# 16-head attentions: the softmax division moved from the mixed heads to the probabilities

### What is the reference?

```python
def attention(x, ctx):                       # blocks 1 and 3; x (4, 1024, 256), ctx (4, 64, 256)
    q = split_heads(layernorm(x) @ Wq + bq)  # 16 heads of 16
    k, v = split_heads(ctx @ Wk + bk), split_heads(ctx @ Wv + bv)
    scores = einsum('bhqd,bhkd->bhqk', q, k) / sqrt(16)
    scores = where(causal, -1e30, scores)    # block 1 only
    attn = softmax(scores, axis=-1)
    out = einsum('bhqk,bhkd->bhqd', attn, v)
    return x + merge_heads(out) @ Wo + bo
```

### Which lines change?

The total of a head's probabilities is now made from `p` itself. After the exponential, VectorE sums each token's 64 probabilities of each head (128 x 1024 to 128 x 16) and takes the reciprocal of the 16 totals. GpSimd multiplies `p` by it in place, with the reciprocal broadcast over the 64 keys, before TensorE turns `p`. The matmuls with `own_head` are gone. The mixed heads are finished as they come, and ScalarE copies them from PSUM to `oT`. `p` has three buffers instead of two (in h3 they lie in the space of weights that are no longer read). The mix and what follows it come one step later.

```diff
@@ -494,12 +495,13 @@
         sb, sem = stage_tools(ctx, k, name)
         kT, kbd = sb("kT", [P, DC * B * KEYS]), sb("kbd", [P, B * DC * PAIR])
         v, vbd = sb("v", [P, B * D]), sb("vbd", [P, B * PAIRS * R])
-        strip_mask, own_head = sb("strip_mask", [P, 2]), sb("own_head", [P, R])
+        strip_mask = sb("strip_mask", [P, 2])
...
         h, hT, qT = sb("h", [P, 2 * D]), sb("hT", [P, 2 * D]), sb("qT", [P, 2 * D])
-        p, pT = sb("p", [P, 2 * WIDE]), sb("pT", [P, 2 * WIDE])
-        mx, rs, oT = sb("mx", [P, HEADS]), sb("rs", [P, D]), sb("oT", [P, 2 * D])
+        p, pT = k.sec2[:, 0:3 * WIDE] if quantised else sb("p", [P, 3 * WIDE]), sb("pT", [P, 2 * WIDE])
+        mx, oT = sb("mx", [P, HEADS]), sb("oT", [P, 2 * D])
+        total, rs = sb("total", [P, 2 * HEADS]), sb("rs", [P, 2 * HEADS])
         p_bank, hq_bank, mix_bank, out_bank = ps[4], ps[5], ps[6], ps[7][:, 0:D]
         q_bank = hq_bank[:, D:2 * D]
         flip = Flip(k, sem, "h", hq_bank)
@@ -508,7 +510,8 @@
         q_made, q_set = sem("q_made"), sem("q_set")
         scored, masked, shifted, exped = sem("scored"), sem("masked"), sem("shifted"), sem("exped")
         p_turned, p_copied = sem("p_turned"), sem("p_copied")
-        mixed, rated, scaled = sem("mixed"), sem("rated"), sem("scaled")
+        summed, rated, weighed = sem("summed"), sem("rated"), sem("weighed")
+        mixed, o_copied = sem("mixed"), sem("o_copied")
         projected, biased, added = sem("projected"), sem("biased"), sem("added")
         v4 = vbd[:, :].rearrange("p (b j w) -> p b j w", b=B, j=PAIRS)
         k4 = kbd[:, :].rearrange("p (b c s) -> p b c s", b=B, c=DC)
@@ -516,8 +519,8 @@
         by_head = scores.rearrange("p g (h j) -> p g h j", j=KEYS)
         FIRST = QuantisedProduct.LAG if quantised else 1
         TURN = FIRST + 2
-        SCORE, MIX, OUT = TURN + 1, TURN + 2, TURN + 3
-        KV = DC + 1 + B * DC + B + B + 1
+        SCORE, RATE, MIX, OUT = TURN + 1, TURN + 2, TURN + 3, TURN + 4
+        KV = DC + 1 + B * DC + B + B
         arrival = arrive(k, sb, sem, x) if arrive else None
         product = QuantisedProduct(k, sb, sem, *quantised, hq_bank[:, 0:P], ps[7][:, D:2 * D]) if quantised else None
         v_bank = (ps[2], ps[3], ps[4], ps[7])
@@ -575,28 +578,26 @@
 
                 def turn_p(i):
                     def turn(t, q, _):
-                        pe.wait_ge(exped, t + 1)
+                        pe.wait_ge(weighed, t + 1)
                         at_least(pe, p_copied, t * HALVES + i)
                         for j in range(4):
-                            at = q * WIDE + i * 512 + j * P
+                            at = t % 3 * WIDE + i * 512 + j * P
                             last = nc.tensor.transpose(p_bank[:, j * P:(j + 1) * P], p[:, at:at + P], ident)
                         last.then_inc(p_turned, 1)
                     return turn
 
                 def mix(t, q, _):
                     pe.wait_ge(p_copied, (t + 1) * HALVES)
-                    at_least(pe, scaled, t)
-                    for total in range(2):
-                        for c in range(DC):
-                            for g in range(G):
-                                at = q * WIDE + (g * DC + c) * PAIR
-                                last = nc.tensor.matmul(mix_bank[g * R:(g + 1) * R, total * D + c * P:total * D + (c + 1) * P],
-                                                        own_head[:, :] if total else v4[:, t // TPB, c * G + g, :],
-                                                        pT[:, at:at + P], start=True, stop=True)
+                    at_least(pe, o_copied, t)
+                    for c in range(DC):
+                        for g in range(G):
+                            at = q * WIDE + (g * DC + c) * PAIR
+                            last = nc.tensor.matmul(mix_bank[g * R:(g + 1) * R, c * P:(c + 1) * P], v4[:, t // TPB, c * G + g, :],
+                                                    pT[:, at:at + P], start=True, stop=True)
                     last.then_inc(mixed, 1)
 
                 def project_o(t, q, _):
-                    pe.wait_ge(scaled, t + 1)
+                    pe.wait_ge(o_copied, t + 1)
                     at_least(pe, added, t)
                     if product:
                         at_least(pe, product.added, min(t + OUT - 2, TILES))
@@ -634,7 +635,13 @@
                 def add_bias(t, q, _):
                     pool.wait_ge(applied, t + 1)
                     nc.gpsimd.tensor_tensor(x[:, cols(t)], x[:, cols(t)], bo, ALU.add).then_inc(biased, 1)
-                flat(([(1, product.clip(pool))] if product else []) + [(FIRST, find_factor)]
+
+                def weigh(t, q, _):
+                    pool.wait_ge(rated, t + 1)
+                    mine = p[:, t % 3 * WIDE:(t % 3 + 1) * WIDE].rearrange("p (h j) -> p h j", j=KEYS)
+                    nc.gpsimd.tensor_tensor(mine, mine, rs[:, q * HEADS:(q + 1) * HEADS].unsqueeze(2).to_broadcast([P, HEADS, KEYS]),
+                                            ALU.mult).then_inc(weighed, 1)
+                flat(([(1, product.clip(pool))] if product else []) + [(RATE, weigh), (FIRST, find_factor)]
                      + ([(0, arrival.add(pool))] if arrival else []) + [(TURN, add_bias)])
 
             @block.vector
@@ -668,16 +675,16 @@
                                 v4[:, b, :, :].rearrange("p j (s d) -> p j s d", s=2),
                                 v[:, b * D:(b + 1) * D].rearrange("p (j s d) -> p j s d", s=2, d=HD),
                                 vmask.unsqueeze(1).unsqueeze(3).to_broadcast([P, PAIRS, 2, HD]), ALU.mult).then_inc(kv_set, 1)
-                        nc.vector.tensor_copy(own_head[:, :].rearrange("p (s d) -> p s d", s=2),
-                                              vmask.unsqueeze(2).to_broadcast([P, 2, HD])).then_inc(kv_set, 1)
-
-                def scale_heads(t, q, _):
-                    dve.wait_ge(mixed, t + 1)
-                    at_least(dve, scaled, t)
-                    nc.vector.reciprocal(rs[:, :], mix_bank[:, D:2 * D]).then_inc(rated, 1)
-                    dve.wait_ge(rated, t + 1)
-                    at_least(dve, projected, t - 1)
-                    nc.vector.tensor_tensor(oT[:, q * D:(q + 1) * D], mix_bank[:, 0:D], rs[:, :], ALU.mult).then_inc(scaled, 1)
+
+                def rate(t, q, _):
+
+                    part = slice(q * HEADS, (q + 1) * HEADS)
+                    dve.wait_ge(exped, t + 1)
+                    nc.vector.tensor_reduce(total[:, part], p[:, t % 3 * WIDE:(t % 3 + 1) * WIDE].rearrange("p (h j) -> p h j", j=KEYS),
+                                            AX, ALU.add).then_inc(summed, 1)
+                    dve.wait_ge(summed, t + 1)
+                    at_least(dve, weighed, t - 1)
+                    nc.vector.reciprocal(rs[:, part], total[:, part]).then_inc(rated, 1)
 
                 def shift(t, q, _):
                     dve.wait_ge(scored, t + 1)
@@ -691,9 +698,9 @@
                     nc.vector.tensor_reduce(mx[:, :].rearrange("p (g h) -> p g h", g=G), by_head, AX,
                                             ALU.max).then_inc(shifted, 1)
                     dve.wait_ge(shifted, t * 2 + 1)
-                    at_least(dve, p_turned, (t - 1) * HALVES)
+                    at_least(dve, p_turned, (t - 2) * HALVES)
                     nc.vector.tensor_tensor(
-                        p[:, q * WIDE:(q + 1) * WIDE].rearrange("p (g h j) -> p g h j", g=G, j=KEYS), by_head,
+                        p[:, t % 3 * WIDE:(t % 3 + 1) * WIDE].rearrange("p (g h j) -> p g h j", g=G, j=KEYS), by_head,
                         mx[:, :].rearrange("p (g h) -> p g h", g=G).unsqueeze(3).to_broadcast([P, G, 4, KEYS]),
                         ALU.subtract).then_inc(shifted, 1)
 
@@ -712,7 +719,7 @@
                     nc.vector.tensor_tensor(x[:, cols(t)], out_bank, x[:, cols(t)], ALU.add).then_inc(added, 1)
                 if product:
                     product.find_scale(dve)
-                flat([(OUT, scale_heads), (SCORE, shift), (FIRST, stats)] + ([(0, product.round(dve))] if product else [])
+                flat([(RATE, rate), (SCORE, shift), (FIRST, stats)] + ([(0, product.round(dve))] if product else [])
                      + [(OUT, add)] + ([(2, product.add(dve))] if product else []) + [(0, make_tables)])
 
             @block.scalar
@@ -744,9 +751,14 @@
 
                 def exponential(t, q, _):
                     act.wait_ge(shifted, t * 2 + 2)
-                    at = slice(q * WIDE, (q + 1) * WIDE)
+                    at = slice(t % 3 * WIDE, (t % 3 + 1) * WIDE)
                     nc.scalar.activation(p[:, at], p[:, at], ACT.Exp, scale=HD ** -0.5).then_inc(exped, 1)
-                flat(([(2, product.copy(act))] if product else []) + [(TURN, copy_h), (MIX, copy_p(0))]
+
+                def copy_o(t, q, _):
+                    act.wait_ge(mixed, t + 1)
+                    at_least(act, projected, t - 1)
```

(2 more changed lines are left out.)

### What did one profiled run look like?

One profiled execution on the slowest core, in us unless ns is written; L12 is line 12 of the kernel. 1 busy time (PEld: TensorE's weight loads), 2 busy tenths in 40 slices (PEclk: granted clock), 3 DMA queues, 4 the chain that ended last, 5 costly groups with the idle time before them and its releaser, 6 DMA issues. The chain is left out here.

```text
span 2090.9 us, 34601 instructions
## 1 busy us (share of the span) xinstructions
PE 1809.2 (87%) x11950; PEld 1281.4 (61%) x11962; DVE 1186.7 (57%) x2986; ACT 781.1 (37%) x1625; POOL 910.0 (44%) x1640
## 2 busy tenths in 40 slices
PE   6717999958987599999699979999688879999995
PEld 4404566647776499999588846666577753444442
DVE  6876766029996500000399825667799943444452
ACT  4611222216665322222154433332366623333331
POOL 5722434434444344444288746665333300143335
PEclk9957999979999799999799989999799969999998
DMA  9120322200001488889200000000000000021111
GB/s 314 41 106 21 116 89 105 79 30 25 27 14 50 160 320 319 328 330 328 91 25 27 9 1 1 1 1 1 1 2 2 2 11 21 21 60 32 32 44 38
DMA packets 59033, 168.52 MB, mean 81 GB/s; under 512 B 11181, under 2 KB 37293, under 8 KB 46125
## 3 DMA queue, kind: packets, MB, share of 16 engines
q0 software_dynamic: 18048, 100.42, 13.1%
q1 hardware_dynamic: 40814, 65.90, 9.9%
HBM read 144.27 MB, written 22.02 MB: 80 GB/s over the span
## 5 line engine op out<-in xcount | busy, mean ns | idle before, releaser
L1795 DVE COPY e_res<-banks 128x256 f32<-128x256 f32 x39 | 16.6, 425 | 271.6 <-PE banks L1757 271.6
L1749 PEld LDWEIGHTS banks<-e_rowsT,e_w 128*128 128x128 f32 x1248 | 147.8, 195 | 6.6 <-DMA e_w<-in_w2b 4.7
L1749 PE MATMUL banks<-e_rowsT,e_w 128*128 128x128 f32 x1248 | 148.1, 278 | 4.3 <-DMA e_w<-in_w2b 4.3
L1757 PE MATMUL banks<-e_w,e_hid 128*128 128x256 f32 x624 | 147.4, 379 | 0.0
L1344 PE MATMUL banks<-ae_w,ae_hid 128*128 128x256 f32 x512 | 123.9, 385 | 0.0
L1334 PE MATMUL banks<-ae_rowsT,ae_w 128*128 128x512 f32 x256 | 121.8, 604 | 1.0 <-ACT ae_rowsT L1251 1.0
L2126 PE MATMUL banks<-sec 128*128 128x512 f32 x256 | 120.5, 603 | 1.9 <-ACT sec L2088 1.9
L1757 PEld LDWEIGHTS banks<-e_w,e_hid 128*128 128x128 f32 x624 | 112.6, 190 | 12.1
L677 DVE RECIPROCAL h_rs<-banks 128x256 f32<-128x256 f32 x64 | 112.0, 1750 | 8.6 <-PE banks L593 8.6
L1784 ACT ACTIVATE e_hid<-banks 128x512 f32<-128x512 f32 x78 | 46.6, 597 | 172.3 <-PE banks L1749 172.3
L1344 PEld LDWEIGHTS banks<-ae_w,ae_hid 128*128 128x128 f32 x512 | 93.5, 190 | 22.5 <-issue 12.3
(11 more groups left out here) (454 smaller groups left out, 4572.5 us busy)
## 6 DMA issues: line engine op xcount, KB each, us to landing
e_w<-in_w1b POOLq DMA_DIRECT2D x39, 1024.0 KB, 5.5
e_w<-in_w2b POOLq DMA_DIRECT2D x39, 1024.0 KB, 7.5
ae_w<-in_w1a SPq DMA_DIRECT2D x8, 1024.0 KB, 4.9
ae_w<-in_w2a SPq DMA_DIRECT2D x8, 1024.0 KB, 7.6
h_got<-expert_results SPq DMA_DIRECT2D x64, 128.0 KB, 2.0
ge_spread<-gates SPq DMA_DIRECT2D x16, 512.0 KB, 6.5
x<-in_x SPq DMA_DIRECT2D x8, 512.0 KB, 6.2
normed_rows<-rows SPq DMA_DIRECT2D x8, 512.0 KB
```

Source lines behind the costliest of these rows:

```text
L1749: last = nc.tensor.matmul(ps[1 + (t * BLOCKS + j) % 3][:, f % PER * P:(f % PER + 1) * P], w1s[:, at:at + P], rowsT[:, q * D + c * P:q * D ...
L1757: last = nc.tensor.matmul(ps[4 + q][:, 0:D], hid[:, f * P:(f + 1) * P], w2s[:, at:at + D], start=(f == 0), stop=(f == FC - 1))
```

### How long did it take before?

| what | value |
|---|---|
| time, median of 3 runs | 2084.68 us (2084.65 to 2088.16) |
| time of the profiled execution, and its span | 2092.57 us, 2090.9 us |
| busy over the span | TensorE 87%, VectorE 57%, GpSimd 44%, ScalarE 37% |
| first and last reciprocal of totals (L677) | 476.1 us, 1690.7 us |
| such reciprocals in 500 to 600 us (h1) | 18 |
| two of them that follow each other in h3 start at | 1554.96 us, 1560.98 us |
| granted TensorE clock, 500 to 600 and 1560 to 1660 us | 1.00, 1.00 |

### What happened to the run time?

Run time went down by 1.3%.

The changed kernel took 2063.86 us (median of 6 runs, 2053.34 to 2076.34) beside 2088.22 us for the kernel before in the same comparison: a ratio of 0.987, with a 95% interval of 0.984 to 0.990. The profiled execution took 2067.18 us, with a span of 2065.5 us.

The account below looks back on a forecast made before the run. The prediction took VectorE to set the pace before, with GpSimd about as full in the first stage after. Gains of 10 and 20 us less 4 us for fill and drain made 26 us: 2059 us, between 2045 and 2074 us.

Parts of the forecast that it names:

- VectorE sets the pace: Where the change acts, VectorE bounds the kernel: busy 98 of 100 us in both 16-head stages.
- the 0.75 us that it was to lose: VectorE time freed per tile: reciprocal 1.75 and multiply 0.43 us removed, sum 1.22 and reciprocal about 0.2 us added.
- The first stage gets about as full on GpSimd as on VectorE: First 16-head stage: GpSimd needs 4.75 us a tile, over 5 us with gaps and slowing; a tile takes about 5.2 us.
- 2.35 us for 1,024: Forecast time of GpSimd's product over 1,024 columns, from 0.73 and 1.27 us for 256 and 512 columns.
- The prediction's 5.5 and 5.2 us: Forecast time of a first-stage tile before and after the change, 0.3 us less.
- the wait that the prediction named in passing: First stage: VectorE must wait about 0.2 us for the exponential before it can sum.
- VectorE and TensorE stay in front in the second stage, about 5.4 us: Second 16-head stage: GpSimd has 2.1 us a tile, so VectorE and TensorE lead; a tile falls 0.65 us from 6.03.
- The 4 us more for filling and draining: Sum and weighing on the last tile's path add about 2 us a stage, 4 us back in all.
- the three terms: Parts of the forecast gain: 10 us in the first stage, 20 us in the second, minus 4 us for fill and drain.
- 10 us for the first stage: First 16-head stage, 32 tiles: 0.3 us less a tile, 10 us in all.
- 20 us for the second: Second 16-head stage, 32 tiles: 0.65 us less a tile, 20 us in all.
- 26 us: Forecast gain of the whole kernel: 10 + 20 - 4 us.

### Why was the prediction right, and where its sum was off?

**The main cause.** VectorE set the pace of both 16-head stages, and the change takes about 0.76 us a tile from it: a reciprocal of 256 columns (1.75 us) and a multiply (0.43 us) give way to a sum (1.22 us) and a reciprocal of 16 numbers (0.25 us), and the row maximum is 0.05 us shorter. A steady tile went from 5.39 to 4.97 us in the first stage and from 6.03 to 5.26 us in the second, and the two stages became 36.2 us shorter. With the totals put back on TensorE 30.6 us of that remained. With the totals taken off TensorE in the kernel before, and VectorE's work kept, no steady tile changed and the time stayed (ratio 1.000, 0.997 to 1.003). The third buffer for `p` and the later mix weren't tried alone; in the kernel before VectorE was idle for under 2 us of 100, about 0.1 us a tile, and more room to wait in could not have given back more than that.

**"VectorE sets the pace" was right**, and so was the 0.75 us that it was to lose. VectorE was busy 98 of 100 us in both stages, and when TensorE fell from 89.8 to 82.0 us without it, nothing came of it. In the second stage the whole 0.77 us arrived.

**"The first stage gets about as full on GpSimd as on VectorE" was wrong.** The prediction drew a line through GpSimd's instructions of 256 and 512 columns (0.73 and 1.27 us) to 2.35 us for 1,024. It called them products, but both rows are adds of two full operands. The product with the broadcast operand took 1.90 us. GpSimd was busy 82 of 100 us, and with the weighing left out altogether a tile took the same. A tile became 0.42 us shorter and not 0.3. (The prediction's 5.5 and 5.2 us are means over masked and other tiles; over eight tiles with one masked, the mean went from 5.57 to 5.16 us.) The Trainium skill ("GPSIMD Engine Reference", 3.1 Elementwise) gives 4,497 ns for an add of two inputs of 2,048 columns; half of that, an estimate of 2.25 us, lies nearly as far off as the line did, and here the measured 1.90 us decides.

**What held the first stage instead** is the wait that the prediction named in passing. VectorE sums a tile in the step right behind its exponential. Exponential 1.06, sum 1.22, reciprocal 0.25, maximum 1.17 and subtraction 1.23 us make a loop of 4.93 us, and VectorE stands still 0.25 us a tile in it. With the sum taken a step later the wait was gone and a tile took 4.78 us.

**"VectorE and TensorE stay in front in the second stage, about 5.4 us" was right but for about 0.1 us**, which the prediction kept back from the 0.75 us without a row for it. A tile took VectorE's 5.26 us. Even with the totals back it was 5.36 us, because they cost TensorE 0.44 us and not the 0.62 us of their busy span, and 0.30 us of that was waiting time. Taking them away is worth 5.6 us on top of VectorE's relief, and nothing in a steady tile without it.

**The 4 us more for filling and draining did not show.** From the keys to the first row maximum, and from the last row maximum to the next stage, the two stages took 28.0 and 31.5 us before and 27.0 and 30.5 us after the change, 2.0 us less together. From the first row maximum to the last they took 174.06 and 186.50 us before and 162.54 and 163.68 us after, 34.3 us less. So each of the three terms made the gain too small: 10 us for the first stage, where the tiles gave 11.5 us, 20 us for the second, where they gave 22.8 us, and 4 us back at the ends, where 2 us were gained.

**The total came out near by luck.** The prediction had 26 us, the two stages gave 36.2, and the medians differ by 24.4. In the profiled executions the difference went to TensorE's clock in a stage that the change doesn't touch: in the trace of the changed kernel the granted clock was halved from 39.8 to 91 us, and the first 16-head stage began 14.4 us late. In other traces of the same and of the old code such a stretch was shorter, missing or elsewhere. That the medians lost their share in the same way is an inference from the mean granted clock: the six runs of the changed kernel go from 2053.34 us at 0.936 to 2076.34 us at 0.923. In a second comparison the medians were 2059.47 and 2093.78 us, 34.3 us apart, and at equal mean clock (0.937) single runs were 2054 to 2055 and 2088.5 us. What makes the clock fall is open, and whether the changed kernel draws such stretches a little more often than the one before, its 10 runs can't tell.

### What carries over to other kernels?

Look first for wide work on an engine that sets the pace which repeats the same number many times: the totals were 16 numbers a token, and their reciprocal was taken over 256 columns. When work moves to an engine with room, ask for the next loop as well as for the next full engine: here a result needed one step too early held the stage, and not the engine that got the work. And where the clock moves a program by 10 to 20 us between runs, measure a change by the length of its own stages in the trace, or compare runs of equal mean clock.

### What did the runs show of the hardware that was not expected?

- A product of 128 x 1024 float32 on GpSimd, in place and with the second operand broadcast over groups of 64, takes 1.90 us, less than the 2.35 us on the line through adds of two full operands with 256 and 512 columns (0.73 and 1.27 us). Whether the broadcast operand or the multiply does it was not tried.
- A reciprocal of 256 columns takes 1.75 us on VectorE, a multiply of the same width 0.43 us, a reciprocal of 16 columns 0.25 us: (1.75 - 0.25) / 240, about 6 ns for a column. The Trainium skill ("VectorE: DVE Perf Modes", Walkthrough: the 8-slice pipeline in each mode) says that the reciprocal is an iterated division on the first two slices; that a column costs several times as much as in the multiply (0.43 us for 256, under 2 ns a column) agrees with it.
- 16 matmuls into four groups of 32 columns, busy 0.62 us by their rows, push what follows by only 0.44 us.
- The same code lost 14 to 23 us in one trace or another to a stretch at half clock: 39.8 to 91 us in one, 657 to 763 us in another. A wait of TensorE of 1.47 us stood before the first of them, and the same wait in another trace left the clock at its higher level.
- The granted clock showed the lower level about 10 us late: from 39.8 us, where the matmuls of 512 columns took 0.62 us instead of 0.38 us from 29.5 us on.
